# Two decoder layers on one core: the first attention's operand form and key products, the early expert split and expert 6's down product

## The chip, the cores and the metric

The kernel runs on one core of a Trainium2 chip. The metric is the device time of one execution in microseconds (us), from the start of the program to its end. Engines are TensorE (PE, with its weight loads PEld), VectorE (DVE), ScalarE (ACT), GpSimd (POOL) and SyncE (SP), which here issues the DMAs.

## The reference

x is 16 batches of 256 rows of 256 numbers; the context is 16 batches of 120 rows. Four blocks each add to x what they make of its normalised rows:

```
x = x + cross_attention(layernorm(x), ctx, mask, Wq, Wkv, Wout, b_out)       # 16 heads of 64
x = x + experts(layernorm(x), Wg, W1, W2, W3)    # each of 8 experts takes its 512 best rows
x = x + second_attention(layernorm(x), ctx, ...) # one head, three side terms
x = x + tanh(layernorm(x) @ weight @ aux_weight1 @ aux_weight2 + bias)

# cross_attention, the part that is changed:
q = x @ Wq.T                      # x normalised: (x - mean) / sqrt(var + eps), by row
k, v = split(context @ Wkv.T)
sim = einsum('bhid,bhjd->bhij', q, k) * 64 ** -0.5     # masked
out = einsum('bhij,bhjd->bhid', softmax(sim), v) @ Wout.T + b_out

# experts: top_k over the rows, a softmax of the chosen scores as weights
h = silu(xg @ W1) * (xg @ W3);  y = (h @ W2) * token_w;  out.at[token_idx].add(y)
```

## The kernel before

There are four parts after each other: `first_attention` (0 to 549 us), `route` (551 to 655), `experts` (655 to 821) and `second_layer` (from 821).

**first_attention.** `pipeline` (L81) calls each engine's `block_of` for one batch after the other; the middle of the run is a loop whose body holds two batches, an even and an odd one. A turn has four slots, g = 0 to 3, and each slot handles a group of four heads. In a slot PE makes the scores of group g (`sim`, L357), transposes the probabilities of the group two slots earlier (L370), then makes the slot's three jobs of the table `JOBS`, and last multiplies those probabilities with v (`values`, L385). A job is a product for another batch, given by its kind, its distance in batches and its part: `xt` (the transposes of the normalised x, L284), `k` (keys, L305, half of a batch's at a time), `q` and `v` (L267 to L269), `y` (the output product), `x1t` and `gate` (the scores of the experts). The jobs take turns in two PSUM banks, so a job waits until the one two before it was read out.

Most products are split: an operand is kept as a leading part (names that end in h or hi) and a rest (l or lo), both of type float32r, and a product is made of three (`mm3`: leading by leading, and the two mixed ones). The keys' product alone is made in plain float32, with 120 columns, one batch at a time.

The softmax of a group goes through the engines: DVE adds the mask's bias to the scores (L621), takes maxima (L630), POOL subtracts them (`shift`, L511), ACT takes exponentials (`exps`, L466, one instruction for each half of the heads), DVE sums them (L638), POOL multiplies by the inverse (`normalise`, L519), PE transposes (L370), and ACT copies the result out of PSUM (L451). ACT also reads the jobs out, and makes the leading part of the attention's output (L459), of which DVE makes the rest (L544). DVE computes the statistics of x and of the new x, and normalises both (L561). SP loads x, the context and the residual x by batch. The weights are loaded at the start in four pieces of 1 MB, and split by ACT (leading) and DVE (rest).

**route.** DVE and PE find each expert's limit score by a search over 32 bits: DVE compares (L1058), PE counts (L881), DVE sets or clears the bit (L1078 to L1086). Beside that PE makes the keys and values of the second attention batch by batch, and ACT reads them out (`read`, L1018 to L1024). Behind the last batch ACT makes the leading parts of the first two experts' up weights (L1035, two casts of 128x2048), and POOL the rests (L847), behind its `partition_all_reduce`. DVE then turns the choice into lists of rows by one-hot tables (r_C at L1153, r_A at L1155) and PE products (L974).

**experts.** Experts come in pairs. PE's `up` makes the hidden values of expert e in four quarters of 24 products, ACT and DVE finish them, PE's `down` makes y, ACT multiplies it with the weights of the rows (`outputs`, L1363), and POOL adds it to x in memory by four indirect DMAs (`scatter`, L1257); a scatter waits until the one of the expert before it has landed, by an e_mark memset (L1253). PE makes down(e - 1) behind up(e).

## Time and profile before

| | us |
|---|---|
| median of 3 runs | 919.59 (919.45 to 920.4) |
| profiled execution | 920.05 |
| its span, first to last instruction | 918.2 |
| busy time of PE | 831.0 |
| busy time of DVE | 639.6 |
| busy time of ACT | 433.0 |
| busy time of POOL | 420.5 |

The busy shares are means over the four parts. The first attention takes 60% of the span and PE is busy there almost without a gap, while in the routing part and at the experts' end the engines wait for each other. Rows of a timeline give start and length; PE's rows overlap, since a product is shown until its result is complete, so that the distance from one start to the next (the pitch) is what a product costs in a row of them. "x32" counts records: a float32 product of PE shows as two.

### The profile page before, as it was taken

Reading aid. Unit: us, or ns where it says so; the run is one execution under the profiler, and the core shown is the slowest. Engines: PE = TensorE matmul, PEld = TensorE weight load, DVE = VectorE, ACT = ScalarE, POOL = GpSimd, SP = SyncE. Lnnn points to the kernel's source line nnn. Section 1 sums busy time; section 2 is a strip of 40 time slices with the busy share of each in tenths; the row PEclk is TensorE's granted clock in tenths of the full one; section 3 lists DMA queues with packets and bytes.
Section 4 is the critical chain, followed back from the end, with each engine's and each line's share of the span. In section 5 each row is a group of like instructions: output and inputs, shape, how many; then the busy total and the mean of one; then the engine's idle time right before and its main releaser. Section 6 shows DMA issues by size and latency. Waiting matters only on the chain. (4 is left out here: it accounts for less than half of the span.)

```text
span 918.2 us, 19072 instructions
## 1 busy us (share of the span) xinstructions
PE 831.0 (90%) x6491; PEld 721.2 (79%) x6491; DVE 639.6 (70%) x1643; ACT 433.0 (47%) x877; POOL 420.5 (46%) x453
## 2 busy tenths in 40 slices
PE   5899999999999999999999777994889999908996
PEld 5788898888889888888987655773779889907885
DVE  3667777767776776777676723778488788506996
ACT  3564464546445545545554413332155655405663
POOL 0365555455555545555554611004314666523665
PEclk9999999999999999999999976996599999957999
DMA  6101101101110110011011015110345455335652
GB/s 242 48 2 53 41 12 53 46 12 47 51 40 11 51 51 22 29 51 40 11 35 36 13 34 217 38 38 1 93 142 135 130 152 108 40 60 156 194 171 91
DMA packets 50709, 64.28 MB, mean 70 GB/s; under 512 B 9953, under 2 KB 47202, under 8 KB 48994
## 3 DMA queue, kind: packets, MB, share of 16 engines
q1 hardware_dynamic: 44514, 55.22, 18.4%
q0 software_dynamic: 6144, 8.39, 5.4%
q8 instruction: 30, 0.49, 0.2%
q14 instruction: 21, 0.17, 0.1%
HBM read 46.81 MB, written 16.79 MB: 69 GB/s over the span
## 5 line engine op out<-in xcount | busy, mean ns | idle before, releaser
L511 POOL TENSOR_TENSOR a_prob<-a_prob,a_negmax 128x480 f32<-128x480 f32 x128 | 123.5, 986 | 193.1 <-DVE a_negmax L630 193.1
L519 POOL TENSOR_TENSOR a_prob<-a_prob,a_rden 128x480 f32<-128x480 f32 x128 | 124.9, 997 | 2.0 <-DVE a_rden L640 2.0
L544 DVE TENSOR_TENSOR a_otl<-ap_pv,a_oth 128x512 fp32r<-128x512 f32 x64 | 44.2, 691 | 88.1 <-ACT a_oth L459 88.1
L466 ACT ACTIVATE a_prob<-a_prob 128x480 f32<-128x480 f32 x128 | 74.0, 602 | 55.6 <-POOL a_prob L511 55.6
L451 ACT COPY a_pt<-ap_t 120x512 f32<-120x512 f32 x128 | 69.3, 589 | 51.1 <-PE ap_t L370 51.1
L357 PEld LDWEIGHTS ap_sim<-a_kt,a_qt 64*128 64x128 f32 x1024 | 62.3, 188 | 24.5 <-issue 24.2
L621 DVE TENSOR_TENSOR a_prob<-ap_sim,a_bias 128x480 f32<-128x480 f32 x128 | 77.6, 647 | 3.3 <-PE ap_sim L357 3.3
L267 PE MATMUL ap_job<-a_xnh,a_wqhi 128*128 128x256 f32 x256 | 76.8, 300 | 2.6 <-DVE a_wqlo L544 1.9
L370 PE MATMUL ap_t<-ident,a_prob 128*120 128x128 f32 x512 | 71.8, 283 | 6.5 <-POOL a_prob L519 6.5
L630 DVE TENSOR_REDUCE a_negmax<-a_prob 128x4 f32<-128x480 f32 x128 | 76.9, 642 | 0.0
L357 PE MATMUL ap_sim<-a_kt,a_qt 64*128 64x120 f32 x1024 | 74.1, 284 | 0.0
L267 PE MATMUL ap_job<-a_wohi,a_oth 128*128 128x256 f32 x256 | 72.0, 281 | 1.5 <-DVE a_otl L544 1.5
L638 DVE TENSOR_REDUCE a_den<-a_prob 128x8 f32<-128x960 f32 x64 | 73.1, 1142 | 0.0
L385 PE MATMUL ap_pv<-a_pt,a_v 120*64 120x256 f32 x512 | 71.5, 401 | 1.4 <-ACT a_pt L451 1.4
L268 PE MATMUL ap_job<-a_xnl,a_wqhi 128*128 128x256 f32 x256 | 72.8, 284 | 0.0
L269 PE MATMUL ap_job<-a_xnh,a_wqlo 128*128 128x256 f32 x256 | 72.8, 284 | 0.0
L269 PE MATMUL ap_job<-a_wohi,a_otl 128*128 128x256 f32 x256 | 71.8, 280 | 0.0
L268 PE MATMUL ap_job<-a_wolo,a_oth 128*128 128x256 f32 x256 | 71.8, 280 | 0.0
L370 PEld LDWEIGHTS ap_t<-ident,a_prob 128*120 128x120 f32 x512 | 55.1, 139 | 15.9 <-POOL a_prob L519 9.1
L305 PE MATMUL ap_job<-a_ctxt,a_wk 128*128 128x120 f32 x512 | 63.1, 284 | 0.7 <-DMA a_wk<-in_wkt 0.7
L305 PEld LDWEIGHTS ap_job<-a_ctxt,a_wk 128*128 128x128 f32 x512 | 61.7, 200 | 1.1 <-issue 1.1
L438 ACT COPY a_qt<-ap_job 128x512 f32<-128x512 f32 x64 | 37.5, 586 | 52.1 <-PE ap_job L269 52.1
(254 smaller groups left out, 2144.7 us busy)
## 6 DMA issues: line engine op xcount, KB each, us to landing
expert_raw<-in_we SPq DMA_DIRECT2D x8, 1536.0 KB, 7.2
a_xin<-in_x SPq DMA_DIRECT2D x16, 256.0 KB, 2.9
a_xres<-in_x SPq DMA_DIRECT2D x16, 256.0 KB, 2.7
x<-a_x SPq DMA_DIRECT2D x16, 256.0 KB, 3.2
xn<-a_xn SPq DMA_DIRECT2D x16, 256.0 KB, 2.2
l_x<-x SPq DMA_DIRECT2D x16, 256.0 KB, 3.0
l_xr<-x SPq DMA_DIRECT2D x16, 256.0 KB, 2.7
out<-l_res SPq DMA_DIRECT2D x16, 256.0 KB, 2.2
```

The costliest lines, as they stand in the source:

```text
L267: nc.tensor.matmul(out_ap, lh, rh, start=start, stop=False)
L268: nc.tensor.matmul(out_ap, lh, rl, start=False, stop=False)
L269: return nc.tensor.matmul(out_ap, ll, rh, start=False, stop=stop)
L305: last = nc.tensor.matmul(bank[:, m * J:(m + 1) * J], wk[:, k, mi * P:(mi + 1) * P], ctxt[p][:, k, :], start=k == 0, stop=k == KD - 1)
L357: last = nc.tensor.matmul(sim_ps[odd][:, at:at + J], qt[b.par][rows, m, t * P:(t + 1) * P], kt[b.par][rows, m, :], start=True, stop=True)
L370: last = nc.tensor.transpose(t_ps[odd][0:J, hh * S + t * P:hh * S + (t + 1) * P], prob[g % 4][:, odd, t * 2 + hh, :], ident[:, :])
L466: nc.scalar.activation(ap, ap, ACT.Exp, scale=DH ** -0.5).then_inc(exped, 1)
L511: nc.gpsimd.tensor_tensor(ap, ap, negmax[g % 2][:, odd, :].unsqueeze(2).to_broadcast([P, TT * 2, J]), ALU.add).then_inc(shifted, 1)
L519: nc.gpsimd.tensor_tensor(ap, ap, rden[g % 2][:, odd, :].unsqueeze(2).to_broadcast([P, TT * 2, J]), ALU.mult).then_inc(normed, 1)
L621: nc.vector.tensor_tensor(prob[g % 4][:, odd, :, :], sim_ps[odd][:, 0:4 * J].rearrange("p (a j) -> p a j", j=J), bias[:, bass.ds(b.n, 1), ...
L630: nc.vector.tensor_reduce(negmax[g % 2][:, odd, :], prob[g % 4][:, odd, :, :], AX.X, ALU.max, negate=True).then_inc(maxed, 1)
L638: nc.vector.tensor_reduce(den[g % 2][:, :, :], prob[g % 4][:, :, :, :], AX.X, ALU.add).then_inc(summed, 1)
```

## The change

In the first attention:

- x is loaded a second time in transposed form (`xt`), by batch. ACT makes its leading part (`lead_x`) and DVE the rest (`rest_x`). The normalised x and its transposes through PE (job `xt`) are gone. The mean is folded into wq: PE multiplies the pieces of wq with a matrix of 1/256 and DVE subtracts that (`centre`). The factor 1/sqrt(var) of a row goes into ACT's exponential as its scale; a scale is by partition, so each half of the heads takes two instructions of 128x240 in place of one of 128x480.
- The keys are made for two batches at once, 240 columns, as split products (48 for two batches), from a context that is loaded and split for two batches. `kt` holds two batches and there is one of it.
- The table `JOBS` differs for even and odd batches: the even turn has the third and fourth part of the keys of its own pair, the odd turn the first and second of the next pair. In slots that don't begin with y (0, 1 and 3) the first job stands ahead of the transposes. ACT's order follows: first job, copies of the probabilities, one half of the exponentials, second job, other half.
- The weights come in twelve pieces of 256 or 512 KB, each split by itself.

In the routing part ACT's casts for the first two experts go into the bit search, in eight pieces of 128x512, one behind the values of each of the batches 6 to 13 (that part of the loop is now written out); POOL makes the rests in eight pieces ahead of its `partition_all_reduce`. At the experts' end, PE makes the first quarter of expert 7's up product, then expert 6's down product, then the other three quarters; ACT's outputs of expert 6 stand between the first and second quarter.

PE in an even turn of the first attention, slot 0, before (ap_sim are scores, ap_t the transposed probabilities, ap_pv their product with v, a_ctxt the context, a_wk the keys' weights):

```order
L357 MATMUL ap_sim<-a_kt,a_qt 128x120 x8
L370 MATMUL ap_t<-ident,a_prob 120x128 x8
L284 MATMUL ap_job<-ident,a_xn 128x128 x4
L305 MATMUL ap_job<-a_ctxt,a_wk 128x120 x16
L385 MATMUL ap_pv<-a_pt,a_v 64x256 x4
```

The same slot after, around the transposes (the scores and nine products like the first three rows stand ahead of these rows):

```order
L328 MATMUL ap_job<-a_ctxh,a_wkhi 128x240
L329 MATMUL ap_job<-a_ctxl,a_wkhi 128x240
L330 MATMUL ap_job<-a_ctxh,a_wklo 128x240
L426 MATMUL ap_t<-ident,a_prob 120x128 x8
L328 MATMUL ap_job<-a_ctxh,a_wkhi 128x240
```

Twelve key products stand between the scores and the transposes, and twelve behind them; the transposes of x (L284) are gone.

POOL in the routing part, before, from its constants on (expert_max is the result of the all-reduce, tokens are the gathered rows of expert 0):

```order
L841 CAST r_row_no<-r_row 128x1
L844 ISA
L844 ISA expert_max<-r_pmax 128x8
L847 ISA
L847 TENSOR_TENSOR expert_up_lo0<-expert_raw0,expert_up_hi0 128x2048
L847 TENSOR_TENSOR expert_up_lo1<-expert_raw1,expert_up_hi1 128x2048
L850 DMA tokens0<-xn1,slots 128x256 x4
```

And after:

```order
L937 CAST r_row_no<-r_row 128x1
L943 TENSOR_TENSOR expert_up_lo0<-expert_raw0,expert_up_hi0 128x512 x4
L943 TENSOR_TENSOR expert_up_lo1<-expert_raw1,expert_up_hi1 128x512 x4
L946 ISA
L946 ISA expert_max<-r_pmax 128x8
L950 DMA tokens0<-xn1,slots 128x256 x4
```

The rests moved from behind the all-reduce to ahead of it, and from two instructions to eight.

ACT at the experts' end, before (e_hid is the hidden value of expert 7, e_y0 the output of expert 6):

```order
L1375 ACTIVATE e_hid0<-ep_u0 128x512
L1378 CAST expert_down_hi1<-expert_raw1 128x1024
L1387 CAST e_hh1<-e_hid0 128x512
L1375 ACTIVATE e_hid1<-ep_u1 128x512
L1387 CAST e_hh1<-e_hid1 128x512
L1375 ACTIVATE e_hid0<-ep_u0 128x512
L1387 CAST e_hh1<-e_hid0 128x512
L1375 ACTIVATE e_hid1<-ep_u1 128x512
L1387 CAST e_hh1<-e_hid1 128x512
L1363 ACTIVATE e_y0<-ep_y0,e_weight0 128x256 x2
L1363 ACTIVATE e_y0<-ep_y1,e_weight0 128x256 x2
```

And after, up to the second quarter:

```order
L1492 ACTIVATE e_hid0<-ep_u0 128x512
L1495 CAST expert_down_hi1<-expert_raw1 128x1024
L1504 CAST e_hh1<-e_hid0 128x512
L1478 ACTIVATE e_y0<-ep_y0,e_weight0 128x256 x2
L1478 ACTIVATE e_y0<-ep_y1,e_weight0 128x256 x2
L1492 ACTIVATE e_hid1<-ep_u1 128x512
L1504 CAST e_hh1<-e_hid1 128x512
```

The two outputs of expert 6 moved ahead of three quarters of expert 7.

The diff, cut to its core:

```diff
-        JOBS = [[("xt", 1, 0), ("k", 1, 0), ("k", 1, 1)],
-                [("q", 1, 0), ("q", 1, 1), ("x1t", -2, 0)],
-                [("q", 1, 2), ("y", -1, 0), ("v", 1, 0)],
-                [("q", 1, 3), ("v", 1, 1), ("gate", -2, 0)]]
+        JOBS = ([[("k", 0, 2), ("k", 0, 3), ("q", 1, 0)],
+                 [("q", 1, 1), ("q", 1, 2), ("x1t", -2, 0)],
+                 [("y", -1, 0), ("v", 1, 0)],
+                 [("q", 1, 3), ("v", 1, 1), ("gate", -2, 0)]],
+                [[("q", 1, 0), ("q", 1, 1)],
+                 [("q", 1, 2), ("q", 1, 3), ("x1t", -2, 0)],
+                 [("y", -1, 0), ("k", 1, 0)],
+                 [("k", 1, 1), ("v", 1, 0), ("v", 1, 1), ("gate", -2, 0)]])
+        def jobs_ahead(beta, g):
+            return int(JOBS[beta.par][g][0][0] != "y")
...
+            pe.wait_ge(average_set, 1)
+            for n in range(4):
+                pe.wait_ge(w_in[PIECES[n]], 16)
+                for k in range(KD):
+                    last = nc.tensor.matmul((t_ps + pv_ps)[n][:, 0:256], average[:, :],
+                                            raw(PIECES[n])[:, k, :], start=k == 0, stop=k == KD - 1)
...
-                    for m in range(4):
+                    for m in range(2):
                         for k in range(KD):
-                            last = nc.tensor.matmul(bank[:, m * J:(m + 1) * J], wk[:, k, mi * P:(mi + 1) * P],
-                                                    ctxt[p][:, k, :], start=k == 0, stop=k == KD - 1)
+                            last = mm3(bank[:, m * 2 * J:(m + 1) * 2 * J], (wk[0][:, k, cols], wk[1][:, k, cols]),
+                                       (ctxh[:, k, :, :].rearrange("p a j -> p (a j)"), ctxl[:, k, :, :].rearrange("p a j -> p (a j)")),
+                                       k == 0, k == KD - 1)
...
                     if b.real():
                         sim(b, g1)
+                    ahead = jobs_ahead(beta, g)
+                    for n in jobs(beta, g)[:ahead]:
+                        job(beta, g, n)
                     if b2.real():
                         transposes(b2, g2)
-                    for n in range(3):
+                    for n in jobs(beta, g)[ahead:]:
                         job(beta, g, n)
...
+                for t in range(TT):
+                    ap = prob[g % 4][:, odd, 2 * t:2 * t + 2, :]
+                    last = nc.scalar.activation(ap, ap, ACT.Exp, scale=rstd_x[b.par][:, t:t + 1])
...
+            for n in range(2):
+                for part in range(4):
+                    pool.wait_ge(expert_hi, 4 * n + part + 1)
+                    w, cols = part // 2, slice((part % 2) * HID, (part % 2 + 1) * HID)
+                    nc.gpsimd.tensor_tensor(up_l[n][:, w, cols], wraw[n][:, w, cols], up_h[n][:, w, cols].bitcast(F32),
+                                            ALU.subtract).then_inc(expert_lo, 1)
             pool.wait_ge(max_set, 1)
             nc.gpsimd.partition_all_reduce(expert_max[:, :], pmax[:, :], P, bass.bass_isa.ReduceOp.max).then_inc(max_all, 1)
-            for n in range(2):
-                pool.wait_ge(expert_hi, n + 1)
-                nc.gpsimd.tensor_tensor(up_l[n][:, :, :], wraw[n][:, 0:2, :], up_h[n][:, :, :].bitcast(F32), ALU.subtract).then_inc(expert_lo, 1)
...
+            act.wait_ge(expert_in, 32)
+            for i in range(3, B // 2 - 1):
+                for c in range(2):
+                    read(i, c)
+                    lead_expert((2 * i + c - 6) // 4, (2 * i + c - 6) % 4)
...
+                if isinstance(i, int) and i == E // 2 - 1 and c == 1:
+                    up(i, c, range(1))
+                    down(E - 2, 0)
+                    up(i, c, range(1, HT))
+                    return
...
+                    if not there and m == 1:
+                        outputs(i, 0)
```

## Rows read from the trace of the kernel before

**Rows 1.** Page, part 1: busy us, share of the span and instructions of each engine.
```profile
PE 831.0 (90%) x6491; PEld 721.2 (79%) x6491; DVE 639.6 (70%) x1643; ACT 433.0 (47%) x877; POOL 420.5 (46%) x453
```

**Rows 2.** Windows, one turn of the loop: start:end, length, busy time by engine, clock, DMA, GB/s.
```profile
403.53:435.48 31.95, 31.95 (x287) 28.19 (x285) 23.47 (x49) 16.62 (x31) 16.73 (x19) 1.00 0.12 37
```

**Rows 3.** Timeline of PE in that turn: start, length, line, operation, tiles, records.
```profile
405.54 0.60 PE L284 MATMUL ap_job<-ident,a_xn 128*128 128x128 f32 x4
405.98 3.79 PE L305 MATMUL ap_job<-a_ctxt,a_wk 128*128 128x120 f32 x32
409.70 1.08 PE L385 MATMUL ap_pv<-a_pt,a_v 120*64 120x256 f32 x8
```

**Rows 4.** Timeline of PE: first product of y, first product of v after y.
```profile
229.17 0.28 PE L267 MATMUL ap_job<-a_wohi,a_oth 128*128 128x256 f32 x1
...
234.83 0.39 PE L267 MATMUL ap_job<-a_wvhi,a_ctxh 128*120 128x512 f32 x1
```

**Rows 5.** Timelines of DVE, POOL and PE in that turn, around group 1's bias.
```profile
412.44 1.21 DVE L621 TENSOR_TENSOR a_prob<-ap_sim,a_bias 128x480 f32<-128x480 f32 x2
...
416.18 1.93 POOL L519 TENSOR_TENSOR a_prob<-a_prob,a_rden 128x480 f32<-128x480 f32 x2
...
418.22 1.09 PE L370 MATMUL ap_t<-ident,a_prob 128*120 128x128 f32 x8
```

**Rows 6.** Timeline of PE: first keys, first scores, batch 15's scores, routing's first products.
```profile
9.69 6.72 PE L305 MATMUL ap_job<-a_ctxt,a_wk 128*128 128x120 f32 x32 [0.69 <-DMA a_wk<-in_wkt]
...
30.35 1.16 PE L357 MATMUL ap_sim<-a_kt,a_qt 64*128 64x120 f32 x16
...
499.20 1.16 PE L357 MATMUL ap_sim<-a_kt,a_qt 64*128 64x120 f32 x16
...
554.76 3.77 PE L860 MATMUL rp_fold<-r_wq_n,r_wk_n 128*128 128x256 f32 x8
```

**Rows 7.** Timelines of POOL and DVE at the end of the routing block.
```profile
626.02 9.14 POOL L847 TENSOR_TENSOR expert_up_lo<-expert_raw,expert_up_hi 128x2048 fp32r<-128x2048 f32 x2 [10.44 <-ACT expert_up_hi L1035]
...
626.73 4.08 DVE L1153 TENSOR_TENSOR r_C<-r_low,r_values_of 128x512 bf16<-128x512 bf16 x1
630.84 4.87 DVE L1155 TENSOR_TENSOR r_A<-r_high,r_values_of 128x1024 bf16<-128x1024 bf16 x1
...
636.35 0.42 DVE L1153 TENSOR_TENSOR r_C<-r_low,r_values_of 128x512 bf16<-128x512 bf16 x1
636.80 0.69 DVE L1155 TENSOR_TENSOR r_A<-r_high,r_values_of 128x1024 bf16<-128x1024 bf16 x1
```

**Rows 8.** Timeline in the bit search (ACT, DVE); last, the page's group of 128x512 copies.
```profile
593.95 0.37 ACT L1024 COPY second_values<-rp_v 120x256 f32 x1 [0.80 <-PE rp_v L904]
...
595.02 0.16 DVE L1080 TENSOR_TENSOR r_flipped<-r_cand,r_bits 128x2 uint32<-128x2 uint32 x1
...
595.34 0.16 DVE L1082 SCALAR_TENSOR_TENSOR r_back<-rp_cnt,r_bits 128x2 uint32<-128x2 f32 x1 [0.15 <-PE rp_cnt L881]
...
L438 ACT COPY a_qt<-ap_job 128x512 f32<-128x512 f32 x64 | 37.5, 586 | 52.1 <-PE ap_job L269 52.1
```

**Rows 9.** Timelines of PE, DVE, ACT and POOL at the experts' end.
```profile
781.39 0.39 PE L1281 MATMUL ep_u<-e_xgh,expert_up_hi 128*128 128x512 f32 x1
...
792.54 0.28 PE L1281 MATMUL ep_y<-expert_down_hi,e_hh 128*128 128x256 f32 x1
...
794.36 0.69 DVE L1458 TENSOR_TENSOR e_hl<-e_hid,e_hh 128x512 fp32r<-128x512 f32 x1 [0.69 <-ACT e_hh L1387]
...
795.57 0.84 ACT L1363 ACTIVATE e_y<-ep_y,e_weight 128x256 f32<-128x256 f32 x2 [1.24 <-PE ep_y L1283]
...
790.18 0.10 POOL L1253 MEMSET e_mark<- 128x1 f32 x1 [2.25 <-DMA x<-e_y,slots]
...
796.69 1.56 POOL L1257 DMA_INDIRECT x<-e_y,slots  x1 [6.41 <-ACT e_y L1363]
...
806.35 1.56 POOL L1257 DMA_INDIRECT x<-e_y,slots  x1
```

More of the change, by code:

```diff
@@ L459, in out_leading, with exps @@
                 nc.scalar.copy(oth[:, 2 * g:2 * g + 2, :].rearrange("p a b -> p (a b)"), pv_ps[g % 2][:, :]).then_inc(o_hi, 1)
[L461 removed]
+            def exps(b, g, odd):
                 n = nth(b, g)
[L463 to L466 removed]
+                if g == 0 and odd == 0:
+                    act.wait_ge(rstd_done[0], b.n + 1)
+                act.wait_ge(shifted, 2 * n + odd + 1)
+                for t in range(TT):
+                    ap = prob[g % 4][:, odd, 2 * t:2 * t + 2, :]
+                    last = nc.scalar.activation(ap, ap, ACT.Exp, scale=rstd_x[b.par][:, t:t + 1])
+                last.then_inc(exped, 1)
             def block_of(beta):
@@ L570, in split_context @@
[L570 to L579 removed]
+                last.then_inc(xn1_done, 1)
@@ new lines, in rest @@
+            def rest(name):
+                dve.wait_ge(w_hi, PIECES.index(name) + 1)
+                lower(piece(name, 1), raw(name), piece(name, 0), w_lo)
+            centre("q0")
+            centre("q1")
+            rest_x(Batch(0, 0))
+            rest("q0")
+            centre("q2")
+            rest("q1")
+            centre("q3")
+            rest("q2")
+            rest("q3")
+            rest_context(Batch(0, 0))
+            for name in ("k0", "k1", "k2", "k3"):
+                rest(name)
```

385 lines of the change are left out of this document (215 added, 170 removed).

## The prediction

> **What bounds the kernel now.** I read the page's busy line first: TensorE (PE) is busy 831.0 of 918.2 us, VectorE (DVE) 639.6, ScalarE (ACT) 433.0, GpSimd (POOL) 420.5 [rows 1]. That is an average over four blocks, so I next took one batch of the first attention by the windows view: in 31.95 us PE is busy for 31.95 at a granted clock of 1.00, while DVE has 8.5 us to spare and ACT and POOL over 15 [rows 2]. There PE's own list is the time: a removed product is a removed microsecond, until another engine's chain becomes late. The timeline of PE prices what is removed [rows 3, 4]. The tightest chain beside it is the softmax, read from the timelines of DVE and POOL: bias at 412.44, normalise from 416.18 for 1.93, so done at 418.11, and PE takes the transposes of that group at 418.22 [rows 5]. It is 0.11 us from being late. Outside the loop I read the start [rows 6], the routing block [rows 7, 8] and the end of the experts [rows 9], where PE isn't the limit.
>
> **First attention, from the first scores on.** The scores of batch 0 start at 30.35 and those of batch 15 at 499.20 [rows 6]. Between them 15 turns of the loop body each make one batch's keys and one batch's transposes of the normalised x. The transposes go: 405.54 to 405.98 is 0.44 each, 15 x 0.44 = 6.6 us. The keys of a batch take from 405.98 to 409.70, 3.72 us, for 32 records of 120 columns, 0.116 each [rows 3]; 15 x 3.72 = 55.8. The change makes 48 products of 240 columns for two batches, 24 a turn, 360 in all. No row shows such a product. The nearest are y's: 48 products of 256 columns with their three-part split go from 229.17 to 234.83, 0.118 each [rows 4]; the transposes' 0.44 for four, 0.11 each, is the shortest pitch in the loop, and the old keys' 0.116 lies between. I take 0.116: by columns alone it would be 0.118 x 240 / 256 = 0.111 (an estimate from y's row), but the old keys' records of half as many columns show that a pitch has a part that doesn't go by columns. 360 x 0.116 = 41.9, and the gain is 13.9; at 0.110 it is 16.2, at 0.118 13.3. Together with the transposes: **-20.5** (-19.9 to -22.8).
>
> This holds only if no other chain makes PE wait. What is added beside PE: the copy and the rest of the transposed x (one ACT copy, one DVE subtraction of 128x512, where before a copy and a subtraction from PSUM stood), and exps in four instructions a group instead of two. Normalising x goes from DVE, so DVE's 23.5 us of a batch does not grow; a turn of PE shrinks to about 30.5, above every other engine's sum. The place to watch is the step that is 0.11 us from late. From the scores of group 1 to the transposes of group 0 PE has nearly the same work after as before, since in that slot y comes first and no product is taken ahead; DVE's list before that bias loses the transposes' subtraction. I cost it at nothing and give the case in which it is late a chance of its own. In the other three slots one product (1.4 us or more) now stands ahead of the transposes, which gives the chain that much more time. ACT has to empty that product before its copies of the transposes; it is idle for 15 us of the batch, which is the cover. ACT's first exps of a batch also waits for the batch's scale, which POOL makes in the third slot of the turn before, ahead of need by two slots. SP's loads are one more per batch (256 KB of transposed x, against two batches' notice); nothing waits behind them but later loads.
>
> **The start.** PE's first keys ran from 9.69 for 6.72 us [rows 6], 0.21 a record where the loop shows 0.116. Now PE first makes the mean of wq: 8 products of two passes, 16 records, at the 3.77 us for 8 such records that the first products of the routing block take [rows 6]: 7.5 us. Then q, as many products as y, 5.7 [rows 4]; two of four parts of the keys, 24 x 0.116 = 2.8; v, twelve products of 512 columns at twice y's pitch, 2.8. From 9.69 that sums to 28.5, and the first piece of wq (256 KB) is there sooner than the 1 MB that ended the wait before; against it DVE has some twenty subtractions of 0.6 to 1.2 us to do in its list before v is free. First scores between 25.4 and 30.4, taken 27.4: **-3.0** (0 to -5).
>
> **Routing.** DVE's two one-hot steps at 626.73 and 630.84 take 4.08 and 4.87 while POOL's two big subtractions run from 626.02 for 9.14; the same steps take 0.42 and 0.69 at 636.35 and 636.80, with POOL idle [rows 7]. DVE is the path there: the slots follow from them. The change does those subtractions earlier, in eight pieces, so 3.66 + 4.18 = 7.8 us go; the next thing late is DVE itself, whose list follows without a wait. The cost: the pieces fall into the bit search, each started by an ACT cast that stands behind the copy of a batch's values. In the search DVE and PE alternate; the copy at 593.95 ends at 594.32, a cast like ACT's 128x512 copy (586 ns) would end near 594.95, and POOL would read SBUF for 9.14 / 8 = 1.14 us from there. DVE's step with two SBUF inputs at 595.02 falls into that, and PE's answer at 595.34 leaves it only 0.16 us of slack [rows 8]. Bounds for a piece: nothing (a step of two columns is not stopped), and 1.14 (it waits for the whole piece). By phase it would wait about 0.9; some pieces will fall otherwise, so I take 0.75, 6.0 for eight. Sum: 6.0 - 7.8 = **-1.8** (-7.8 to +1.3). ACT's casts delay the next batch's copies behind them, but DVE's and PE's steps of the search don't wait for those.
>
> What the rows show is that a DVE operation with two SBUF inputs is stretched to the length of POOL's operation, 4.08 against 0.42 [rows 7]. The Trainium skill, "SBUF — State Buffer", section "Who interferes with whom", says why: such an operation shares a read port with GpSimd's reads, and the pair is held for a whole instruction. It speaks against the early split: taken in full, every piece that meets such a step blocks it to its end, eight times. The trace agrees on the large steps; no run here shows it for steps of two columns. By that rule in full the sum is the rival C below.
>
> **The experts' end.** The last expert's up product runs from 781.39 to 792.54, 2.79 per quarter; expert 6's down product follows, its first y is multiplied at 795.57 (3.03 later) and its scatter starts at 796.69 (1.12 later). The last scatter starts at 806.35, when the one before is done: 9.4 us per scatter is what bounds the tail [rows 9]. Moved behind the first quarter, the down product starts at 784.18, its scatter could go at 788.3, but POOL is free only at 790.18 [rows 9], so it goes at 790.4 and is done at 799.8. The last three quarters end at 792.54 + 5.44 = 797.98. The rest of the hidden values is done 2.51 after up ends (794.36 + 0.69 - 792.54), so the last down product starts at 800.5, its y is there 3.03 + 1.12 later: the last scatter starts at 804.65, not 806.35. **-1.7**. What is late then is PE's own chain, no longer the scatter.
>
> **Sum.** -20.5 - 3.0 - 1.8 - 1.7 = -27.0. The profiled execution took 920.05 (span 918.2, 1.85 around it), so 893.05; the median is 0.46 below that execution: **892.6**.
>
> **The rivals.** A, the forecast, has the loop without waits. B: POOL's pieces don't stop the small steps of the search; the routing block keeps its 7.8 and the time is 886.6. For it: the steps are short and may slip in before a piece. Against: 594.95 to 596.1 covers the one at 595.02 [rows 8]. C: every piece blocks, 8 x 1.14 = 9.1, routing is 1.3 slower and the time 895.7. D: the softmax chain, 0.11 from late [rows 5], becomes late by half a microsecond a turn, since exps are split and ACT's copies stand between them: 15 x 0.5 = 7.5, 900.1. For it: DVE's bias waits there behind a step that ACT releases. Against: DVE loses work ahead of it. E, slower: a split product of 240 columns doesn't run at the rate of 256. No split product under 256 columns is in the trace. If it went at the rate of the old fp32 keys, 3.72 / 16 = 0.233 per 120 columns, it would take 0.465, 24 of them 11.2 a turn against 3.72, +111.6 in all; with the other terms (-6.6 - 3.0 - 1.8 - 1.7) 1018. It decides from (55.8 + 13.1) / 360 = 0.19 us per product on. Against it: the pitches of all shapes, 0.110 to 0.118, lie close together [rows 3, 4]. F, the start gains nothing, as DVE's list is as long as the old wait: 895.6.
>
> **How the numbers follow.** A 0.53, B 0.12, C 0.12, D 0.12, E 0.08, F 0.03. A's own bounds are 892.6 - 2.3 (pitch 0.110) - 2 (start) = 888.3 and 892.6 + 0.6 + 3 = 896.2; with B and D the range is 885 to 901, which leaves out E and the tails. A difference of about 0.2%, 1.8 us, is what a measurement can tell from none here; only E is on the other side: faster 0.92, same 0.00, slower 0.08.
>
> **What would show it.** The keys' group with 384 products in all, each 0.116 after the one before (E: above 0.19); first scores of batch 15 some 448 us after those of batch 0 (D: PE idle ahead of the probabilities' transposes, released by POOL's normalise or ACT's exps); first scores near 27; the one-hot steps at 0.42 and 0.69 and, in the search, DVE's steps with two inputs at 0.16 (B) or near 1 us (A, C) eight times; the last scatter released by ScalarE's y. The forecast is wrong if PE waits in the loop, or if the new keys' pitch is off.

## The result, and the profile after

The changed kernel takes 903.06 us (901.12 to 904.69, 4 runs) against 919.86 (4 runs) of the kernel before: ratio 0.9822, 95% interval 0.9806 to 0.9837. It is faster by 16.8 us, where 27 were forecast, and it lies above the range. Repeated beside the experiments on another chip it took 900.42 against 917.82, ratio 0.9811 (0.9793 to 0.9828).

The page's lines that answer to [rows 1], after:

```profile
span 902.1 us, 18781 instructions
PE 817.9 (91%) x6315; PEld 705.8 (78%) x6315; DVE 625.3 (69%) x1616; ACT 460.1 (51%) x1012; POOL 427.5 (47%) x460
```

PE has 13 us less to do, and DVE 14. ACT has 27 us more, mostly since the exponentials in pieces of 240 columns are busy for 112.9 us where those of 480 took 74.0. To see where the 16.1 us of the two spans come from, I cut both traces at the same events (starts of rows in the timelines):

| stretch, ended by the start of | before | forecast | after | after, repeat |
|---|---|---|---|---|
| first scores | 30.35 | 27.4 | 29.21 | 28.30 |
| batch 15's scores | 468.85 | 448.4 | 456.22 | 455.65 |
| the last product of y | 43.05 | 43.05 | 44.85 | 43.55 |
| the experts' first transposes | 113.24 | 111.4 | 108.01 | 109.26 |
| the last scatter | 150.86 | 149.2 | 152.28 | 151.96 |
| (to the end of the span) | 111.85 | 111.85 | 111.53 | 110.08 |

Two stretches miss by much: the one between the scores, 7.3 to 7.9 us short of its gain, and the routing, 2.1 to 3.4 better than forecast. The start gave 1.1 to 2.1 of 3.0, the experts lost 1.1 to 1.4 where 1.7 were to be gained. Between the scores, a turn of the kernel before less the forecast gain (1.37 us) is what was forecast of it: batch 1's turn is 4.9 us longer than that, the six later odd turns 4.2 together, and the others are 1.2 shorter.

**The key products cost about what was forecast.** Three of them at the start, in the timeline of PE (start, length, line, operation, records):

```profile
19.25 0.27 PE L328 MATMUL ap_job<-a_ctxh,a_wkhi 128*128 128x240 f32 x1
19.36 0.27 PE L329 MATMUL ap_job<-a_ctxl,a_wkhi 128*128 128x240 f32 x1
19.47 0.27 PE L330 MATMUL ap_job<-a_ctxh,a_wklo 128*128 128x240 f32 x1
```

0.11 from start to start, where 0.116 was taken and 0.19 was the point from which the change would lose. In the loop twelve of them take 1.43 to 1.45 us up to the next kind of product, 0.12 each, since the first step of a group can be 0.2. The rival E is out. What is left over is PE's waits. The windows of two turns, an odd and an even one (columns as in [rows 2]):

```profile
362.09:393.30 31.21, 30.93 (x275) 27.10 (x273) 22.43 (x47) 18.23 (x39) 17.51 (x19) 1.00 0.15 50
393.30:423.76 30.46, 30.46 (x274) 26.71 (x273) 22.25 (x46) 17.89 (x38) 16.61 (x18) 1.00 0.14 43
```

The even turn is as forecast (30.5); the odd one is 0.75 longer. Its third slot holds the wait. The timelines of PE, DVE and ACT there:

```profile
375.65 1.09 PE L426 MATMUL ap_t<-ident,a_prob 128*120 128x128 f32 x8
377.02 0.36 PE L328 MATMUL ap_job<-a_wohi,a_oth 128*128 128x256 f32 x1 [0.28 <-DVE a_otl L630]
...
376.18 0.69 DVE L630 TENSOR_TENSOR a_otl<-ap_pv,a_oth 128x512 fp32r<-128x512 f32 x1 [2.37 <-ACT a_oth L533]
...
374.32 0.88 ACT L542 ACTIVATE a_prob<-a_prob,a_rstd_b 128x240 f32<-128x240 f32 x2
375.10 0.57 ACT L517 COPY a_x1t<-ap_job 128x512 f32<-128x512 f32 x1
375.56 0.59 ACT L533 CAST a_oth<-ap_pv 128x512 fp32r<-128x512 f32 x1
```

y's first product can't start before DVE's rest of the attention's output (376.18 to 376.87), and that waits for ACT's leading part, which stands behind the second half of the exponentials and a copy. From the transposes to y is 1.37 here; in the even turn it is 0.85. So in these six turns it was not the transposes that came late, as rival D had it, but the product behind them.

Batch 1's turn is the other part: 34.15 us, where 30.63 stood before. The timelines of DVE, POOL, ACT and PE at its beginning, and the windows view with its clock:

```profile
48.41 1.23 DVE L630 TENSOR_TENSOR a_wolo<-a_stage,a_wohi 128x1024 fp32r<-128x1024 f32 x1 [0.26 <-ACT a_wohi L471]
49.56 1.21 DVE L730 TENSOR_TENSOR a_prob<-ap_sim,a_bias 128x480 f32<-128x480 f32 x2
...
51.41 1.93 POOL L597 TENSOR_TENSOR a_prob<-a_prob,a_negmax 128x480 f32<-128x480 f32 x2 [3.12 <-DVE a_negmax L739]
...
52.43 0.88 ACT L542 ACTIVATE a_prob<-a_prob,a_rstd_b 128x240 f32<-128x240 f32 x2 [2.58 <-POOL a_prob L597]
53.21 0.56 ACT L503 COPY a_v<-ap_job 120x512 f32<-120x512 f32 x1
...
53.83 0.39 PE L328 MATMUL ap_job<-a_xth,a_wqhi 128*128 128x256 f32 x1 [1.76 <-ACT a_v L503]
...
53.80:55.00 1.20, 1.17 (x10) 1.17 (x10) 0.00 (x0) 1.20 (x4) 1.20 (x2) 1.00 0.02 7
55.50:58.00 2.50, 2.50 (x14) 2.50 (x13) 2.24 (x4) 2.13 (x4) 0.00 (x0) 0.50 0.00 0
```

The rest of an output weight (a_wolo, 1.23 us) stands ahead of the next bias on DVE, so the whole softmax chain is late: POOL waits 3.12 us, ACT behind it 2.58, and ACT's copy that empties PE's bank stands behind those exponentials. PE waits 1.76 us; behind the wait its granted clock is first 1.00 and then 0.50, the lower of the two levels (1.2 GHz). A second rest, at 56.01, delays the next bias in the same way.

The third stretch of the table loses by waits too, at the end of the attention. PE ahead of transposes of batch 15 there, after and, last, before:

```profile
498.00 0.65 PE L426 MATMUL ap_t<-ident,a_prob 128*120 128x128 f32 x4 [1.36 <-POOL a_prob L605]
...
512.44 0.65 PE L370 MATMUL ap_t<-ident,a_prob 128*120 128x128 f32 x4 [0.18 <-POOL a_prob L519]
```

In the repeat that wait is 0.38. The low clock isn't the difference: in all three traces PE spends 10 to 11 us of this stretch at it. Here, and in batch 1's third slot (0.58 and 0.29 us of waiting for POOL's normalise), the transposes are late as rival D had it; in the turns between they are not.

### The profile page after: what moved, and what is told of

It reads as the page before. It is cut to its first block and busy times, and to the rows that moved or that the text cites. A ratio compares the mean times of both kernels' runs of the same rounds, so it can differ in the third digit from the quotient of the medians.

```text
span 902.1 us, 18781 instructions
## 1 busy us (share of the span) xinstructions
PE 817.9 (91%) x6315; PEld 705.8 (78%) x6315; DVE 625.3 (69%) x1616; ACT 460.1 (51%) x1012; POOL 427.5 (47%) x460
## 3 DMA queue, kind: packets, MB, share of 16 engines
q1 hardware_dynamic: 48098, 59.42, 20.4%
## 5 line engine op out<-in xcount | busy, mean ns | idle before, releaser
L542 ACT ACTIVATE a_prob<-a_prob,a_rstd_b 128x240 f32<-128x240 f32 x256 | 112.9, 490 | 79.2 <-POOL a_prob L597 77.6
L413 PEld LDWEIGHTS ap_sim<-a_kt,a_qt 64*128 64x128 f32 x1024 | 62.1, 187 | 24.1 <-issue 23.1
L328 PE MATMUL ap_job<-a_xth,a_wqhi 128*128 128x256 f32 x256 | 77.7, 303 | 2.6 <-ACT a_v L503 1.8
L330 PE MATMUL ap_job<-a_xth,a_wqlo 128*128 128x256 f32 x256 | 72.4, 283 | 0.0
L329 PE MATMUL ap_job<-a_xtl,a_wqhi 128*128 128x256 f32 x256 | 72.1, 282 | 0.0
L426 PEld LDWEIGHTS ap_t<-ident,a_prob 128*120 128x120 f32 x512 | 57.6, 141 | 14.1 <-POOL a_prob L605 12.2
L1366 POOL DMA_INDIRECT x<-e_y,slots x32 | 53.8, 1681 | 15.0 <-issue 8.4
L1355 POOL DMA_INDIRECT tokens<-xn,slots x28 | 28.3, 1012 | 54.7 <-DVE e_prod L1537 46.0
```

Of the source, the lines that this page charges most:

```text
L328: nc.tensor.matmul(out_ap, lh, rh, start=start, stop=False)
L329: nc.tensor.matmul(out_ap, lh, rl, start=False, stop=False)
L330: return nc.tensor.matmul(out_ap, ll, rh, start=False, stop=stop)
L413: last = nc.tensor.matmul(sim_ps[odd][:, at:at + J], qt[b.par][rows, m, t * P:(t + 1) * P], kt[rows, m, b.par, :], start=True, stop=True)
L426: last = nc.tensor.transpose(t_ps[odd][0:J, hh * S + t * P:hh * S + (t + 1) * P], prob[g % 4][:, odd, t * 2 + hh, :], ident[:, :])
L542: last = nc.scalar.activation(ap, ap, ACT.Exp, scale=rstd_x[b.par][:, t:t + 1])
```

## The experiments

The theory behind the first runs was "order": PE's products cost what was said, and the missing gain lies at a few places where the new orders of ACT and DVE put a step ahead of one that PE waits for. Its rival was that the products, the clock or the start-up are simply dearer. The runs come from three chips, each with the kernel before beside it (917.8 to 918.8 us); across chips the ratios are compared.

**The changed kernel again.**

> The changed kernel unaltered, as the base of the runs beside it. Both theories: 901 to 905 us; scores of batch 0 near 29.2 us, batch 15's 456 us later. It also shows which stretches at the half clock (1.2 GHz) come back: ahead of y at the end of the attention (1.2 us lost in the first trace), in the experts' first pair (1.2 us) and ahead of the last down product (1.7 us). If they are set by the program they are all there again; if they are chance, one or two are gone and the span is 1 to 3 us shorter.

900.42 us. The table has its stretches. Batch 1's turn is 34.16 again, the third slots of odd turns 10.44 to 10.66 again: every profile with these orders has them. The tail (scatter 5 to scatter 7) is 25.85 again, but further down it is shorter in kernels with the same order there. The stretch up to the last product of y was 1.3 shorter: that one differs from execution to execution.

**The output weights' split inside the slot.**

```diff
                         pt_copy(b2, g2)
+                    if not beta.at_least(1) and beta.at_least(0) and g >= 2:
+                        lead(f"o{g - 2}")
...
                             lead_x(Batch(0, 1))
-                    if not beta.at_least(1) and beta.at_least(0) and g >= 2:
-                        lead(f"o{g - 2}")
...
+                    if not beta.at_least(1) and beta.at_least(0) and g >= 2:
+                        rest(f"o{g - 2}")
                     if b2.real():
                         out_rest(b2, g2)
-                    if not beta.at_least(1) and beta.at_least(0) and g >= 2:
-                        rest(f"o{g - 2}")
```

> The two pieces of the output weights are split inside the slot (ScalarE's cast ahead of the exponentials, VectorE's rest ahead of the rest of the output, where it waits 1.9 us anyway) and not at the slot's end. Theory 'order': the piece's rest, 1.23 us and its wait, stood ahead of the next bias, and batch 1's turn (34.2 us against 31.2 of a later odd turn) loses by it: 2 to 3 us less, that turn near 31.5. Rival 'clock and start-up': the turn is long by the half clock and by the products that are new there; it stays above 33.5 and the time is the same within 0.7 us.

898.27 us, 2.15 less. Batch 1's turn is 30.67 (34.16), while batch 0's grew by 0.76. The same place in the timelines of DVE and POOL:

```profile
45.52 1.31 DVE L630 TENSOR_TENSOR a_wolo<-a_stage,a_wohi 128x1024 fp32r<-128x1024 f32 x1
47.48 0.69 DVE L630 TENSOR_TENSOR a_otl<-ap_pv,a_oth 128x512 fp32r<-128x512 f32 x1 [0.65 <-ACT a_oth L533]
48.09 1.21 DVE L730 TENSOR_TENSOR a_prob<-ap_sim,a_bias 128x480 f32<-128x480 f32 x2
...
45.71 2.92 POOL L605 TENSOR_TENSOR a_prob<-a_prob,a_rden 128x480 f32<-128x480 f32 x2
49.94 1.93 POOL L597 TENSOR_TENSOR a_prob<-a_prob,a_negmax 128x480 f32<-128x480 f32 x2 [0.65 <-DVE a_negmax L739]
```

The bias follows the rest of the output at once, POOL's wait shrinks from 3.12 to 0.65, and PE's wait of 1.76 and the low clock behind it are gone from the trace. "Order" holds here. What batch 0 lost is in the fourth row: POOL's normalise takes 2.92 in place of 1.93 beside the moved rest, and PE waits 0.42 and 0.29 for it.

**The output's leading part ahead of the x1 copy.**

```diff
+                    if g == 1 and b2.real():
+                        out_leading(b2, g2)
                     for n in jobs(beta, g)[2:]:
                         job(beta, g, n)
-                    if b2.real():
+                    if g != 1 and b2.real():
                         out_leading(b2, g2)
```

> In the second slot ScalarE casts the attention's output ahead of copying the transposed x1 (one copy, 0.57 us), all else equal. Theory 'order': in odd turns y waits 0.5 us for the rest of that output, so 0.5 us go in each of 7 odd turns: 3 to 3.5 us less, odd third slots 10.15 us in place of 10.65. Rival 'product price': the third slot of odd turns is longer because the key product behind y costs more than forecast; it stays at 10.6 and the time is the same.

897.89 us, 2.5 less; from batch 2's scores to batch 15's it is 396.89 against 399.78 and 400.35. That is 2.9 to 3.5 in six odd turns, not seven: batch 1's turn gained nothing (34.35). The place in the timelines of PE, ACT and DVE:

```profile
373.36 1.09 PE L426 MATMUL ap_t<-ident,a_prob 128*120 128x128 f32 x8
374.25 0.36 PE L328 MATMUL ap_job<-a_wohi,a_oth 128*128 128x256 f32 x1
...
372.81 0.56 ACT L533 CAST a_oth<-ap_pv 128x512 fp32r<-128x512 f32 x1
373.28 0.59 ACT L517 COPY a_x1t<-ap_job 128x512 f32<-128x512 f32 x1
...
373.41 0.69 DVE L632 TENSOR_TENSOR a_otl<-ap_pv,a_oth 128x512 fp32r<-128x512 f32 x1 [1.88 <-ACT a_oth L533]
```

y now starts 0.89 behind the transposes, and the odd third slots are 9.94 to 10.22. The key product behind y was not the reason.

**The experts' pieces two batches earlier.**

```diff
...
+            for i in range(2, B // 2 - 2):
                 for c in range(2):
                     read(i, c)
-            act.wait_ge(expert_in, 32)
-            for i in range(3, B // 2 - 1):
+                    lead_expert((2 * i + c - 4) // 4, (2 * i + c - 4) % 4)
...
-                    lead_expert((2 * i + c - 6) // 4, (2 * i + c - 6) % 4)
...
```

> The eight casts and rests of the experts' weights stand behind the values of batches 4 to 11, two batches earlier. Theory 'all-reduce behind the pieces': GpSimd begins the 5.7 us ahead of its all-reduce only when the last piece is done, and VectorE waits 3.1 us for the result; begun 6 us earlier, that wait is gone: 3 us less, and one more step of the search is stretched (0.5 more). Rival: the 5.7 us begin with the maxima that the all-reduce reads (VectorE, at the end of the search); the wait stays 3 us and the time is the same.

First the place in the changed kernel, in the timelines of POOL and DVE:

```profile
601.30 1.29 POOL L943 TENSOR_TENSOR expert_up_lo<-expert_raw,expert_up_hi 128x512 fp32r<-128x512 f32 x1 [2.57 <-ACT expert_up_hi L1129]
604.42 1.26 POOL L943 TENSOR_TENSOR expert_up_lo<-expert_raw,expert_up_hi 128x512 fp32r<-128x512 f32 x1 [1.83 <-ACT expert_up_hi L1129]
611.39 0.39 POOL L946 PARTITION_ALL_REDUCE expert_max<-r_pmax  x1 [5.71 <-issue]
...
601.50 1.11 DVE L1189 TENSOR_TENSOR r_flipped<-r_cand,r_bits 128x2 uint32<-128x2 uint32 x1
...
611.82 0.42 DVE L1230 TENSOR_TENSOR r_grown<-scores,expert_max 128x256 f32<-128x256 f32 x1 [3.10 <-POOL expert_max L946]
...
617.40 0.37 DVE L1262 TENSOR_TENSOR r_C<-r_low,r_values_of 128x512 bf16<-128x512 bf16 x1
617.80 0.69 DVE L1264 TENSOR_TENSOR r_A<-r_high,r_values_of 128x1024 bf16<-128x1024 bf16 x1
```

The one-hot steps are at 0.37 and 0.69, as forecast (4.08 and 4.87 in [rows 7]). A step of the search is stretched from 0.16 to 1.11 by the piece that began 0.2 earlier. And, forecast by nobody, DVE waits 3.10 us for the all-reduce: its 5.71 us of issue begin only when the last piece ends. With the pieces earlier:

```profile
597.10 1.27 POOL L943 TENSOR_TENSOR expert_up_lo<-expert_raw,expert_up_hi 128x512 fp32r<-128x512 f32 x1 [1.83 <-ACT expert_up_hi L1129]
604.31 0.39 POOL L946 PARTITION_ALL_REDUCE expert_max<-r_pmax  x1 [5.94 <-issue]
...
607.81 0.42 DVE L1230 TENSOR_TENSOR r_grown<-scores,expert_max 128x256 f32<-128x256 f32 x1
```

The issue takes 5.94 from the end of the last piece again, and r_grown doesn't wait: from the search's end to the one-hot steps 13.20 in place of 16.00. So the issue doesn't begin with the input, the rival: that is ready 7.9 us before the all-reduce in the first case and 1.9 in the second. The last 23 steps of the search take 38.64, against 37.95 with seven pieces in it. 898.83 us, 1.6 less where 2.5 were expected; the intervals of the times overlap, so it is the trace that shows the place.

**The tail's move undone.**

```diff
-                if isinstance(i, int) and i == E // 2 - 1 and c == 1:
-                    up(i, c, range(1))
-                    down(E - 2, 0)
-                    up(i, c, range(1, HT))
-                    return
...
```

ACT's outputs of expert 6 go back to their old place with it.

> Of the change, the move at the experts' end alone is undone: expert 6's down product stands behind all of expert 7's up product again. Theory 'clock': the move bought 1.7 us of order and lost them, since PE now waits 2.4 us ahead of the last down product and makes its first half at 1.2 GHz; undone, the two lowest scatters (5 to 7) lie 25.9 us apart against 25.9 to 26.1 with it, and the time is the same within 0.7 us. Rival, the prediction's own term: undone it costs 1.7 us.

901.26 us, ratio 0.9815, the changed kernel's own. Scatter 5 to scatter 7 is 25.91 us, with the move 25.85 and 26.13. In the two profiles of the changed kernel the move is worth nothing. Why (timelines of PE, ACT and POOL in the first of them, then the window):

```profile
784.77 0.36 PE L1390 MATMUL ep_y<-expert_down_hi,e_hh 128*128 128x256 f32 x1 [2.44 <-ACT e_hh L1504]
...
789.46 0.84 ACT L1478 ACTIVATE e_y<-ep_y,e_weight 128x256 f32<-128x256 f32 x2 [2.71 <-PE ep_y L1392]
...
790.57 1.56 POOL L1366 DMA_INDIRECT x<-e_y,slots  x1 [6.29 <-ACT e_y L1478]
...
784.70:787.60 2.90, 2.83 (x17) 2.86 (x18) 1.84 (x9) 0.30 (x1) 0.00 (x0) 0.67 0.01 3
```

From the down product's start to the first y is 4.69 us, where [rows 9] had 3.03: PE waits 2.44 for the hidden values, and then has a granted clock of 0.67 in the mean of the first 2.9 us. In the old order the last down product followed another one without a gap. The wait of 2.44 us is in all eleven profiles with the moved order and nothing put into the gap. In seven the clock fell behind it, and the stretch from scatter 5 to scatter 7 is 25.9 to 26.2; in four (out_first, old_route, no_ahead, plain_keys) it stayed at 1.00, and the stretch is 24.5 to 24.7. So the order is worth 1.2 to 1.5 us where the clock stays, and nothing where it falls.

**The early split undone.** The casts stand behind the search again, and POOL's two rests behind the all-reduce, as in the kernel before.

```diff
+            for n in range(2):
+                pool.wait_ge(expert_hi, n + 1)
+                nc.gpsimd.tensor_tensor(up_l[n][:, :, :], wraw[n][:, 0:2, :], up_h[n][:, :, :].bitcast(F32), ALU.subtract).then_inc(expert_lo, 1)
...
-                    lead_expert((2 * i + c - 6) // 4, (2 * i + c - 6) % 4)
...
+            act.wait_ge(expert_in, 32)
+            for n in range(2):
+                nc.scalar.copy(up_h[n][:, :, :], wraw[n][:, 0:2, :]).then_inc(expert_hi, 1)
```

> Of the change, the early expert split alone is undone: casts behind the search, two rests of 128x2048 behind the all-reduce. Theory 'order': the one-hot steps take 4.1 and 4.9 us again (7.8 back), the search loses its stretched steps (1.5 to 2 less) and the wait for the all-reduce goes (2.8 less): 3 to 3.5 us slower than the changed kernel. Rival, the stretched steps in full: eight of them cost 9.1, so undone it is 1.3 faster. Prediction's taken value: 1.8 slower.

904.04 us (901.02 to 905.46), ratio 0.9853 (0.9829 to 0.9878): slower by 2.9 to 3.9 than the two measurements of the changed kernel (0.9822 and 0.9811); the interval overlaps with that of the first. The trace has it by parts: one-hot steps at full length again,

```profile
609.02 4.07 DVE L1254 TENSOR_TENSOR r_C<-r_low,r_values_of 128x512 bf16<-128x512 bf16 x1
613.12 4.87 DVE L1256 TENSOR_TENSOR r_A<-r_high,r_values_of 128x1024 bf16<-128x1024 bf16 x1
```

7.87 more from there to the experts (28.74 against 20.87), 2.19 less in the last 23 steps of the search (35.76 against 37.95), 2.78 less behind it: 2.9 in the sum. So a piece costs the search 0.31 us, not 0.75.

**No job ahead of the transposes.**

```diff
         def jobs_ahead(beta, g):
-            return int(JOBS[beta.par][g][0][0] != "y")
+            return 0
...
                         pt_copy(b2, g2)
+                    job(beta, g, 0)
```

> Of the change, only the order of PE is undone in which one job stands ahead of the transposes; ScalarE copies the transposes first again. Theory 'short odd slot': only in the second slot of odd turns is the normalise less than a job's length ahead (1.0 us against 1.4 to 1.5), so 0.5 us more in 7 odd turns: 3 to 4 us slower. Rival 'cover everywhere': all three slots a turn lose about a microsecond, 15 x 3 = 45 us slower. Rival 'of no use': the same within 0.7 us.

899.55 us, ratio 0.9796 (0.9776 to 0.9817): a little faster, if anything, so this theory of mine fell and "of no use" stands. The second slot of odd turns grew by 0.17 (6.63), not 0.5, and in the loop every other slot that had a job ahead shrank by 0.03 to 0.06.

**v's weights first.** The third and fourth piece of the keys' weights aren't needed until after the first scores; v's are.

```diff
-        PIECES = ("q0", "q1", "q2", "q3", "k0", "k1", "k2", "k3", "v0", "v1", "o0", "o1")
+        PIECES = ("q0", "q1", "q2", "q3", "k0", "k1", "v0", "v1", "k2", "k3", "o0", "o1")
...
-            for name in ("k0", "k1", "k2", "k3"):
+            for name in ("k0", "k1", "v0", "v1"):
                 rest(name)
...
```

> At the start the two pieces of v's weights are loaded and split ahead of the third and fourth piece of the keys' weights, and ahead of the statistics and the mask; nothing else differs. Theory 'VectorE's list': PE waits 2.8 us for the rest of v's first piece and 1 us for the second and then runs at the half clock; first scores near 25.5 in place of 28.3 to 29.2, about 3 us less in all. Rival 'transfers': v's pieces land no sooner than they are split now, first scores stay above 28 and the time is the same.

First scores at 25.79, as expected (28.3 and 29.2 without it); 898.78 us, ratio 0.9795, which is 1.5 to 2.5 less and not the expected 3, with overlapping intervals. The start was bound by the order in which ACT and DVE split the pieces, not by transfers.

**Plain keys.**

```diff
-                            last = mm3(bank[:, m * 2 * J:(m + 1) * 2 * J], (wk[0][:, k, cols], wk[1][:, k, cols]),
-                                       (ctxh[:, k, :, :].rearrange("p a j -> p (a j)"), ctxl[:, k, :, :].rearrange("p a j -> p (a j)")),
-                                       k == 0, k == KD - 1)
+                            last = nc.tensor.matmul(bank[:, m * 2 * J:(m + 1) * 2 * J], wk[0][:, k, cols].bitcast(F32),
+                                                    ctxh[:, k, :, :].rearrange("p a j -> p (a j)").bitcast(F32), start=k == 0, stop=k == KD - 1)
```

> The keys of two batches as 16 plain float32 products of 240 columns in place of 48 split ones (the rests of weights and context are left out of the keys, so the keys are less exact). Theory 'columns': a plain product passes its columns in two records at half the rate, 2 x 0.21 to 0.23 us, so 6.7 to 7.4 us for two batches against 5.35 split: 0.7 to 1 us a turn, 10 to 15 us slower than the changed kernel. Rival 'weight loads': a record costs 0.11 us whatever its columns, 32 of them 3.5 us: 13 us faster.

909.07 us, ratio 0.9896, 7 to 8 slower than the split keys by the ratios and a little under the 10 to 15 expected. In the loop eight records take 1.45 to 1.72 us, 0.20 to 0.22 from start to start: a plain product of 240 columns is two records of nearly twice the time of a split one. That is the low end of "columns"; a price of 0.11 whatever the columns, the rival, is out.

**The mended orders together**, first with one job ahead and then without.

> The changed kernel with four mended orders together: the output weights' split inside the slot, the output's leading part ahead of the x1 copy, the experts' pieces two batches earlier, v's weights first. Theory 'order', if the four gains add up as seen one at a time (2.1, 2.5, 1.6 and 1.6 to 2 us): 892 to 893 us, ratio 0.972 to 0.973 to the kernel before. Rival 'shared cover': they take from the same slack, and the time is that of the best of them, 897 to 898.

> As best1, and no job stands ahead of the transposes. Theory 'of no use' (seen alone: 0.9 us faster, within the scatter): the same as best1 within 1 us. Rival 'chain': with y no longer late, the second slot of odd turns shows what it costs (6.63 against 6.46 us), 7 x 0.2 and the third slots beside it: 1.5 to 4 us slower than best1.

888.65 us (887.18 to 891.9), ratio 0.9688 (0.9663 to 0.9714), and 890.0, ratio 0.9695 (0.9671 to 0.972): the same. Both beat the two kernels of this case. The trace of the second has a loss and a gain: batch 0's last slot takes 10.09 in place of 7.13, where PE waits 2.04 for the normalise, and the even turns 30.33 in place of 30.46. So the job ahead is of no use in the loop, but of use ahead of it. The four gains add up, and 3 to 4 us more than expected came with them. The profiles show two places of that, neither touched by the four orders: the first eight steps of the search, and the experts' first pair, whose first scatter comes 0.9 to 1.0 us sooner behind the experts' first transposes. The windows of those eight steps in the changed kernel, its repeat and best1:

```profile
541.65:563.57 21.92, 17.79 (x91) 14.75 (x92) 10.15 (x63) 8.67 (x33) 1.43 (x6) 0.81 0.59 216
538.88:562.13 23.25, 19.72 (x91) 16.32 (x92) 10.15 (x63) 8.80 (x33) 1.43 (x6) 0.71 0.56 205
530.41:550.83 20.42, 16.89 (x91) 13.79 (x92) 10.16 (x64) 8.80 (x33) 1.42 (x6) 0.84 0.62 233
```

PE has the same 91 records in each, and the time is shorter the higher the mean granted clock (0.71 to 0.84). From first scores to batch 15's, best1 takes 450.49 us, where 448.4 was forecast of the changed kernel.

**PE kept busy ahead of the last down product.**

```diff
...
                     up(i, c, range(1, HT))
+                    for n in range(20):
+                        nc.tensor.transpose(t_ps[n % 2][:, 0:P], ident[:, :], ident[:, :])
```

> best1 with 20 transposes of the identity into unused banks between the last up product and the last down product, so that PE does not stand idle there for 2.4 us; they take about 2.1 us and nothing reads them. Theory 'clock': the first half of the last down product then runs at the full clock in every execution; last scatter 14.5 us behind the one before it, not 16.2, and the time up to 1.6 us under best1. Rival 'data': the first half is slow because its operands come late; 16.2 stays and the time is the same or the 20 transposes delay it further.

The windows at the start of the last down product, in this kernel and, last, in best1 (there from 0.45 us ahead of it):

```profile
768.70:771.50 2.80, 2.77 (x23) 2.80 (x24) 1.80 (x9) 0.30 (x1) 0.00 (x0) 1.00 0.01 3
...
768.50:771.50 3.00, 2.55 (x13) 2.58 (x14) 2.22 (x10) 0.30 (x1) 0.03 (x1) 0.61 0.01 3
```

The granted clock stays at 1.00, and the scatter follows after 14.71 us in place of 16.20. The slow half doesn't come from late operands, then. That the 20 transposes kept the clock up is likely but not shown by one profile: in four other kernels with the move (out_first, old_route, no_ahead, plain_keys) the same stretch took 14.5 to 14.6 without any help. The time, 888.02 (884.96 to 891.03), is 0.6 under best1 and not to be told from it.

## Why the prediction was wrong, point by point

**What bounds the kernel, and the price of the products: right.** With the transposes of x gone and the keys at 0.12 with their changes of kind, where 0.116 was taken, the even turns came out at the forecast 30.5. The reason for 0.116 was not right: the old keys' price was to show a part that doesn't go by columns, but plain float32 records of 240 columns cost 0.20 to 0.22 where those of 120 cost 0.116, so that price says little of a split product.

**"This holds only if no other chain makes PE wait" is the step that failed, with "I cost it at nothing" behind it.** It is most of the miss: 7.9 of some 11 us. The chain beside PE, 0.11 us from late in [rows 5], was followed to the transposes and no further. What became late in the loop is the next thing in the same slot: before, a q product stood between the transposes and y (2.36 us from one to the other); the new table puts y right behind them (0.84), and its operand goes through ACT's cast and DVE's rest. That is 0.5 to 0.7 us in each of six odd turns, and the run out_first took 2.9 to 3.5 of it away. Rival D had the size of a turn right (15 x 0.5 forecast, 6 x 0.5 and more measured) and the wrong place there; that its time, 900.1, lies near the measured 903.06 is luck. "The cover", ACT's 15 idle us of a batch, was no cover: what counts is what stands ahead of the cast at that moment, not idle time in the mean.

**The turns between start and loop were not priced at all, and they hold the larger part.** The weights' staging went from the front of the attention into the first two batches, and the sum took 15 turns as equal. Batch 1's turn lost 4.9 us. Moving the split of the output weights took 3.5 of that, 2.2 to 2.7 net (o_gap). Batch 1's third slot is still longer there, 11.2 against 10.4 to 10.7 in later odd turns; the trace shows PE waiting 0.17 and 0.29 for POOL's normalise in it, and why that is late has not been tried apart. At the end of the attention, which the sum left as it was, 0.5 to 1.8 us went the same way.

**The start: mis-sized.** 1.1 to 2.1 us in place of 3.0. The prediction's own sum came to 28.5, and the first scores came at 28.3 and 29.2; it took 27.4 since the first piece lands sooner. DVE's list, which it named, was what held v back (PE waits 2.76 us until 24.86, and the rest of v's first piece is done at 24.76), and v_first gave what was missing.

**Routing: mechanism right, both sizes off.** The 7.8 us came in full (7.87). A stretched step costs as foretold (0.16 to 1.11), but it delays the search by 0.31 a piece and not 0.75. Only every other of the seven pieces in the search meets the two-input step (four at 1.11); the others stretch r_bits (three at 0.77). Of four steps, two become longer by 0.72 and 0.40, and the next two shorter by 0.24 and 0.17; why they are shorter has not been tried. 2.2 us for seven pieces, in place of 6.0. Missed was the all-reduce that the pieces were put ahead of, 2.8 us, though the list of POOL shows it in the order rows. Its 5.7 us could not be seen in the trace of before, where the all-reduce stood behind 60 us of waiting. In the sum the order gained 2.9 where 1.8 were forecast. The rest of the 2.1 to 3.4 us by which routing beat the forecast is the search's first eight steps, 21.9 and 23.3 against 24.1; they differ with the granted clock between profiles of the same code (20.4 to 24.1).

**The tail: wrong.** The order is worth 1.2 to 1.5 us (1.7 forecast) in the profiles where the clock stays, and in those of the changed kernel it was lost to the lower clock, behind the gap of 2.44 us that moving the down product left ahead of the last one. The sum had that gap (2.51), but took the 3.03 us of [rows 9], measured behind a busy PE, for a product behind an idle one. The 1.1 to 1.4 us that the experts lost in the table lie ahead of the tail, for the most part in the first pair: its first scatter comes 1.0 to 1.1 later, behind another stretch at the low clock (last section).

What the Trainium skill says of DVE and GpSimd ("SBUF — State Buffer", section "Who interferes with whom") is borne out for steps of two columns: the one with two SBUF inputs took 1.11 instead of 0.16. The section also counts tensor_scalar among the operations that can contend; the trace agrees, r_bits with one SBUF input took 0.77:

```profile
597.99 0.77 DVE L1187 TENSOR_SCALAR r_bits<-r_bits 128x2 uint32<-128x2 uint32 x1
```

Rival C made of that the full length of every piece, and there the measurement decides: the blocking is real, and 0.31 of a piece's 1.27 us reaches the path.

## What to carry to other kernels

Where PE is the bound, price the removed products by their pitch, and then walk every operand of each product that changed its neighbours, not only the chain that was tight before: a product that used to stand in between was cover. A mean share of idle time of an engine is no cover; look at what stands ahead of the one step at the one moment. And when a step moves, look for a gap that it leaves on PE: a duration measured behind a busy PE isn't that of the same work behind a wait.

## What the runs showed of the hardware

- A split product of 240 columns takes 0.11 us in a row of them, a plain float32 one of the same size two records of 0.20 to 0.22 each; plain records of 120 columns take 0.116.
- partition_all_reduce is preceded by 5.5 to 5.9 us of issue on POOL when work stands right ahead of it, and these begin when that work has ended, not when its input is there (5.71 and 5.94 behind the last piece, 7.9 and 1.9 behind the input). Behind a wait of 57 to 60 us it starts 0.14 after its input (before and old_route).
- A DVE step of two columns can be held for a microsecond by a POOL operation that reads SBUF, also with one SBUF input (1.11 and 0.77 for 0.16). Not each is: r_reached, with 128 columns of one SBUF input and a scalar by row, kept its 0.34 beside the same piece as r_bits. It goes the other way round too: POOL's normalise took 2.92 in place of 1.93 beside a DVE rest of 1.31 (o_gap).
- The same wait of PE can leave the clock high or low. The 2.44 us ahead of the last down product were followed by a mean granted clock of 0.53 to 0.74 over 2.9 us in seven profiles and of 1.00 in four. Ahead of the second expert's up product PE waits 2.74 to 2.79 us in all fourteen profiles; the clock falls behind it in ten, and stays in the kernel before, best1, best2 and the kernel with the 20 transposes. The windows around it, of the kernel before and of the changed one:

```profile
670.00:680.00 10.00, 7.23 (x37) 5.79 (x36) 7.80 (x19) 4.42 (x8) 0.94 (x1) 1.00 0.44 160
...
653.00:663.00 10.00, 7.25 (x29) 5.75 (x28) 6.66 (x17) 4.54 (x8) 1.66 (x2) 0.83 0.37 149
```

The first has a mean clock of 1.00, the second of 0.83. Where it falls, the first scatter comes 44.9 to 45.7 us behind the experts' first transposes, elsewhere 44.1 to 44.4. The rows don't show what decides it, and no run was made on it.
